# Order of the seam between the first and second product: loads, stores, bank copies and splits

## The chip, the cores and the metric

The kernel runs on one core of one Trainium2 chip. The metric is device time in microseconds (us) of one execution, as the median of several. Engine names are those of the profile: PE is TensorE, DVE VectorE, ACT ScalarE, POOL GpSimd, SP the engine that issues most transfers.

## The reference

A state-space convolution feeds a feed-forward layer with a routed side path, and the sum goes through a layer norm and a residual:

```python
y = irfft(rfft(u_m, n) * rfft(kernel, n))[..., :L] + u_m * D      # per batch and channel
hid = y * mask
h = relu(hid @ up_w) ** 2                     # 1024 -> 2048
shared = h @ down_w                           # 2048 -> 1024
moe = ((hid @ fc1_w) @ expert_w) * sum(top2(hid @ gate_w))
routed = moe @ fc2_w                          # 512 -> 1024
out = x + layernorm(shared + routed) * gamma + beta
```

x has 64 x 64 rows of 1024 float32. All matrix products are done in float16 pairs: a value is a high half plus a low half, and each product is high by high, high by low and low by high.

## The kernel before, in words

After a startup (scales, the convolution kernel, fc1 with expert folded into one matrix) the rows are worked in 8 blocks, B = 0 to 7, of 512 rows each. A block has a first product (hidden by up and by the folded routed weights, to a 2560-wide middle, cut in 10 units of 256 columns) and a second product (middle by down and fc2), each with Strassen's 7 products in place of 8. During a block's second product the PE program also holds the turns (transposes), convolutions and energies of the next block's four row groups, t = 4B+4 to 4B+7.

Block 0 is special, because the weights are not yet split and summed. Its first product runs straight from split stages: `first_unit(u)` (L1390 to L1411) for u = 0 to 9, 96 matmuls of 256 columns each, standard product of four quarters in four accumulators. Meanwhile the weight stream that all later stages read is prepared and stored to DRAM:

- A unit u of up is split into a high half (`split_high`, ACT, L1077) and a low half (`split_low`, DVE, L1601); SP stores it (`store_split`, L809, L810). Unit u on PE waits for `split_lo`. Units 0 to 4 are split before the seam, 5 to 9 in it.
- A unit d of down is loaded (`load_down`, SP, L819, 1 MB, two buffers by parity of d). `three_high` and `three_low` (ACT L1086/L1087, DVE L1605) split the products that take a quarter as it is; `store_three` (L826, L827) stores them. `four_diffs` (DVE, L1527 three times and L1621) forms the four differences in place, `four_high` and `four_low` (ACT L1098, DVE L1605) split them into one shared stage, and `store_four` (L833, L834, 768 and 256 KB) stores that. `four_high(d)` waits until `store_four(d-1)` has landed, because the stage is shared (d = 9 has another stage). `load_down(d+2)` waits for `four_low(d)`, as it overwrites its buffer.
- `take_unit(u)` on ACT copies the two banks of unit u (`take_bank`, L1122/L1124) and squares them (`first_squares`, L1129). PE's unit u waits for the banks of unit u-3.
- `hop_sums`, `hop_high`, `hop_low` (DVE L1527, L1700 to L1703; ACT L1176, L1180; DVE L1712) form the second product's operands of a pair p of units.

Each engine does this in the order that its function `down_pair(a, splits)` writes out by hand, for a = 0, 2, 4, 6; the pair 8 is written out separately on ACT and DVE. Pair 2 carries the splits 5 and 6, pair 4 the splits 7 and 8, pair 6 the split 9. All engines are strictly in order and are tied by semaphores alone.

The second product is `half_product(B, h)` (L1454 to L1482), h = 0 to 27: i = h // 4 is the Strassen product, g = h // 2 % 2 the row half, and part = h % 2 chooses weight group 14 + 2i + part (1280 KB each, `load_weights`, L879), waited for at g = 0. Before block 0's first half product PE waits for `take_unit(9)`'s two banks. Between half products stand, for block 0: turn(4,0) after h = 0, turn(4,1) after h = 1, convolve(4,0) after h = 2, convolve(4,1) after h = 3. turn(4,1) waits for `u_copy(4,0)` on ACT (L1026), and that for `four_low(9)`, as its buffer lies over a raw buffer of down; so does the convolution's slab, loaded by `next_slab(4)` (L120). convolve needs slab and u_copy(4,1).

SP's `load_weights(0, gi)` waits until the pieces it reads have landed in DRAM: for groups 14 to 16 the splits and all or part of the threes, and for group 16 the fours of the first half as well (L869 to L874). Group 17 waits for the fours of all units and for the half product h = 2, whose group it overwrites. `load_x(5)` on ACT waits for `x_low(4)` on DVE (L1539) and then issues two transfers of x; POOL's `mask_x(5)` (L959) waits for them.

Of the kernel before, what the change touches and what calls it, by code (L numbers as in the profile page):

```python
# [43 lines left out]
UNITS = 10  # L44
# [582 lines left out]
def main(nc, arena, k_dram, wst, x, up_w, down_w, fc2_w, ln_gamma, ln_beta, out,  # L627
         x_mask, mask, id16, ones16, ones32, gate, pair_scale, scales, rho, tau, amax, slab_in):
    s_up, s_w1, s_gate, s_down, s_fc2, s_q, s_aux, s_c, s_route, s_theta = (scales[:, k:k + 1] for k in range(10))
    with ExitStack() as ctx:  # L630
# [173 lines left out]
        def _(sp):  # L804
            def store_split(u):
                sp.wait_ge(split_lo, u + 1)
                at, k = first_row(u), (u + 1) % 5
                src = split_stage[k].rearrange("p b a m -> p b (a m)")
                sp.dma_start(wst.ap()[:, at:at + 7:6, :], src[:, 0:2, :]).then_inc(split_stored[k], 16)  # L809
                sp.dma_start(wst.ap()[:, at + 10:at + 11, :], src[:, 3:4, :]).then_inc(split_stored[k], 16)  # L810

            def load_down(d):
                if d >= 2:
                    sp.wait_ge(four_lo, d - 1)
                if is_routed(d):
                    c, src, far = d - ROUTED[0], fc2_w, 2
                else:
                    c, src, far = up_unit(d), down_w, KT
                sp.dma_start(down_raw[d % 2].rearrange("p (c h) m -> p c (h m)", c=2),  # L819
                             src.rearrange("(c p) m -> p c m", p=P)[:, c:c + far + 1:far, :]).then_inc(raw_in[d % 2], 16)  # L820

            def store_three(d):
                at = 70 + d
                sp.wait_ge(three_lo, d + 1)
                src = down_three[d % 2].rearrange("p b a m -> p b (a m)")
                sp.dma_start(wst.ap()[:, at:at + 1, :], src[:, 0:1, :]).then_inc(three_stored[d % 2], 16)  # L826
                sp.dma_start(wst.ap()[:, at + 30:at + 51:20, :], src[:, 1:3, :]).then_inc(three_stored[d % 2], 16)  # L827

            def store_four(d):
                at = 70 + d  # L830
                sp.wait_ge(four_lo, d + 1)
                src = four_stage(d).rearrange("p b a m -> p b (a m)")
                sp.dma_start(wst.ap()[:, at + 20:at + 61:20, :], src[:, 0:3, :]).then_inc(four_stored, 16)  # L833
                sp.dma_start(wst.ap()[:, at + 10:at + 11, :], src[:, 3:4, :]).then_inc(four_stored, 16)  # L834
# [17 lines left out]
            def load_weights(B, gi):  # L852
                n = GROUPS * B + gi
                before = group_before(n)
                if before is None:
                    if n < 17:
                        done = 6 + n - 14
                        sp.wait_ge(u0_prod, 2 * done + 2)
                        for u in (done - 1, done):
                            sp.wait_ge(split_stored[(u + 1) % 5], 64)  # L860
                    else:
                        sp.wait_ge(sum_stored, 48 * UNITS)
                else:
                    B0, m = divmod(before, GROUPS)
                    if m < 14:
                        sp.wait_ge(u_prod, 70 * (B0 - 1) + 5 * m + 5)
                    else:
                        sp.wait_ge(d_half, 28 * B0 + 4 * ((m - 14) // 2) + 3 + m % 2)
                if B == 0:  # L869
                    last = 4 if n % 2 == 0 else 9  # L870
                    sp.wait_ge(three_stored[0], 32 * (last // 2 + 1))
                    sp.wait_ge(three_stored[1], 32 * ((last + 1) // 2))
                    if gi >= 16:
                        sp.wait_ge(four_stored, 32 * (last + 1))  # L874
                if B == 1 and gi < 14:
                    sp.wait_ge(sum_stored, 48 * min(2 * ((5 * gi + 4) // 14) + 2, UNITS))
                at = 5 * gi
                s = group_slot(n)
                sp.dma_start(ring[:, s:s + 5, :], wst.ap()[:, at:at + 5, :]).then_inc(w_in[group_place(n)], 16)  # L879
# [25 lines left out]
            def down_pair(a, splits):  # L905
                store_three(a)
                store_three(a + 1)
                store_four(a)
                if a + 2 < UNITS:
                    load_down(a + 2)  # L910
                for u in splits[:1]:
                    store_split(u)
                for u in splits[1:]:
                    store_split(u)
                store_four(a + 1)
                if a + 2 < UNITS:
                    load_down(a + 3)

            down_pair(0, ())
            down_pair(2, (5, 6))  # L920
            down_pair(4, (7, 8))
            down_pair(6, (9,))
            load_weights(0, 14)
            down_pair(8, ())
            load_weights(0, 15)
            load_weights(0, 16)
            for gi in range(17, GROUPS):
                load_weights(0, gi)
                if gi in LATE_LOADS:
                    u = LATE_LOADS[gi]  # L930
                    if u > EARLY:
                        store_sum(u - 1)
                    load_late(u)
# [73 lines left out]
        def _(act):  # L1007
# [29 lines left out]
            def load_x(t):  # L1037
                if t >= 4:
                    act.wait_ge(x_lo, t - 1)
                elif t == 3:  # L1040
                    act.wait_ge(x_lo, 1)
                load_x_pair(act, x, x_buf(t)[0], t, x_buf(t)[1])
# [29 lines left out]
            def split_high(u):  # L1072
                k = (u + 1) % 5
                if u >= 5:
                    act.wait_ge(u0_prod, 2 * (u - 5) + 2)
                    act.wait_ge(split_stored[k], 32)
                act.activation(split_stage[k][:, :, 0, :], split_raw(u), ACT.Copy, scale=up_scale(u)).then_inc(split_hi, 1)  # L1077
# [11 lines left out]
            def four_high(d):  # L1089
                if d == UNITS - 1:  # L1090
                    act.wait_ge(u0_prod, 2 * UNITS)
                    act.wait_ge(split_stored[0], 64)
                elif d:
                    act.wait_ge(four_stored, 32 * d)
                else:
                    act.wait_ge(sum_stored, 48 * EARLY)
                act.wait_ge(four_diff, d + 1)
                act.activation(four_stage(d)[:, :, 0, :], down_raw[d % 2], ACT.Copy, scale=down_scale(d)).then_inc(four_hi, 1)  # L1098
# [157 lines left out]
            def down_pair(a, splits):  # L1256
                three_high(a)
                if a:
                    hop_high(0, a // 2 - 1, 1)
                three_high(a + 1)  # L1260
                four_high(a)
                take_unit(a)
                for u in splits[:1]:
                    split_high(u)
                four_high(a + 1)
                for u in splits[1:]:
                    split_high(u)
                take_unit(a + 1)

            for p in range(4):  # L1270
                if p:
                    hop_high(0, p - 1, 0)
                down_pair(2 * p, ((), (5, 6), (7, 8), (9,))[p])
            hop_high(0, 3, 0)
            three_high(8)
            hop_high(0, 3, 1)
            three_high(9)
            x_high(4)
            load_x(5)
            take_unit(8)  # L1280
            take_unit(9)
            hop_high(0, 4, 0)
            four_high(8)
            four_high(9)
            hop_high(0, 4, 1)
            next_slab(4)
            down_phase(0)
# [234 lines left out]
        def _(dve):  # L1522
# [91 lines left out]
            def four_diffs(d):  # L1614
                raw = down_raw[d % 2]
                b11, b12, b21, b22 = (raw[:, k, :] for k in range(4))
                dve.wait_ge(three_lo, d + 1)
                tt(b11, b12, b11, ALU.subtract)
                tt(b12, b22, b12, ALU.subtract)
                tt(b22, b22, b11, ALU.subtract)  # L1620
                dve.tensor_tensor(b21, b21, b22, ALU.subtract).then_inc(four_diff, 1)  # L1621
# [218 lines left out]
            def down_pair(a, splits):  # L1840
                three_low(a)
                four_diffs(a)
                if a:
                    hop_low(0, a // 2 - 1, 1)
                three_low(a + 1)
                four_low(a)
                if a == 0:
                    route_weights(0)
                for u in splits[:1]:
                    split_low(u)  # L1850
                four_diffs(a + 1)
                four_low(a + 1)
                for u in splits[1:]:
                    split_low(u)

            down_pair(0, ())
            hops_begin(0)
# [3 lines left out]
            hops_begin(1)  # L1861
            down_pair(4, (7, 8))
            hops_begin(2)
            down_pair(6, (9,))
            scale_x(4)
            hops_begin(3)
            three_low(8)
# [1 line left out]
            three_low(9)  # L1869
            x_low(4)  # L1870
            four_diffs(8)
            hop_low(0, 4, 0)
            four_diffs(9)
            four_low(8)
            hop_sums(0, 4)
            four_low(9)
# [69 lines left out]
```

## Time and profile before

| | us |
|---|---|
| median of 3 runs (lowest, highest) | 2045.17 (2044.56, 2049.83) |
| profiled execution | 2044.93 |
| its span (first to last instruction) | 2043.1 |
| mean granted TensorE clock | 0.956 |

The profile comes from the one profiled execution. Instruction times are in us from the span's start. Block 0's first product stands from 183 to 310 us, its second product from 324 to 479 us, and the seven other blocks behind it. A row of a timeline merges neighbouring instructions of one line; the bracket is the engine's idle time ahead of it and what ended it.

### The profile page before, as it was taken

How to read it: one execution, taken by the hardware profiler on the slowest of the kernel's cores; microseconds unless marked ns; L12 is line 12 of the kernel's file. 1: busy time of each engine (PE TensorE's matmuls, PEld its weight loads, DVE VectorE, ACT ScalarE, POOL GpSimd, SP SyncE). 2: the span in 40 equal slices, each digit the busy share in tenths (PEclk: the TensorE clock that was granted, in tenths of full speed). 3: DMA queues.
4: the chain of work that ended last, by engine and by line, in shares of the span. 5: the costliest groups of instructions: out<-in, count | busy, mean ns of one | idle time of the engine just before them, and what ended most of it. 6: DMA issues, size and time to landing. Idle time of an engine off the chain costs nothing. (4 is left out here: it accounts for less than half of the span.)

```text
span 2043.1 us, 31898 instructions
## 1 busy us (share of the span) xinstructions
PE 1826.6 (89%) x13512; PEld 1236.0 (60%) x13514; DVE 1225.0 (60%) x2024; ACT 693.5 (34%) x818; POOL 273.7 (13%) x207
## 2 busy tenths in 40 slices
PE   6647973989999999999999999999999999999991
PEld 3435861447855587557855786558755785568640
DVE  7589886546853478436943586447843684358404
ACT  5344564123442145213532234214521353223301
POOL 0012000110211102110311121110211031111101
PEclk9668986999999999999999999999999999999996
DMA  9546665879766466655766577646765576646642
GB/s 268 183 144 216 242 237 217 235 250 320 243 226 206 181 236 228 207 180 212 243 217 206 190 243 235 203 175 235 238 206 183 212 243 217 206 180 223 247 155 72
DMA packets 122785, 437.13 MB, mean 214 GB/s; under 512 B 15571, under 2 KB 42259, under 8 KB 95763
## 3 DMA queue, kind: packets, MB, share of 16 engines
q1 hardware_dynamic: 100978, 386.86, 54.2%
q10 hardware_dynamic: 21664, 48.24, 9.6%
q8 instruction: 106, 1.74, 0.3%
q14 instruction: 37, 0.30, 0.0%
HBM read 381.29 MB, written 53.77 MB: 213 GB/s over the span
## 5 line engine op out<-in xcount | busy, mean ns | idle before, releaser
L1479 PE MATMUL banks<-arena 128*128 128x512 f16 x3360 | 756.0, 381 | 39.1 <-DMA arena<-weight_stream 25.2
L1447 PE MATMUL banks<-arena 128*128 128x256 f16 x5880 | 650.2, 273 | 23.0 <-DVE arena L1668 20.5
L1447 PEld LDWEIGHTS banks<-arena 128*128 128x128 f16 x5880 | 572.1, 98 | 98.6 <-DVE arena L1668 18.8
L1479 PEld LDWEIGHTS banks<-arena 128*128 128x128 f16 x3360 | 322.9, 98 | 406.4 <-DMA arena<-weight_stream 25.6
L1781 DVE TENSOR_TENSOR arena<-banks,arena 128x512 f32<-128x512 f32 x80 | 55.2, 690 | 285.5 <-PE banks L1479 284.9
L985 POOL TENSOR_TENSOR arena<-arena 128x256 f32<-128x256 f32 x128 | 135.4, 1087 | 676.0 <-DMA arena<-in_x 653.0
L1712 DVE TENSOR_TENSOR arena<-arena 128x768 f16<-128x768 f32 (+1 forms) x160 | 187.8, 1215 | 19.3 <-ACT arena L1176 10.9
L1350 PE MATMUL wide_bank<-arena 128*128 128x512 f16 (+7 forms) x1344 | 175.4, 287 | 2.1 <-ACT arena L1026 2.1
L1668 DVE TENSOR_TENSOR arena<-banks,arena 128x512 f32<-128x512 f32 x175 | 120.7, 690 | 94.3 <-PE banks L1447 88.3
L1350 PEld LDWEIGHTS wide_bank<-arena 128*128 128x128 f16 x1344 | 118.3, 98 | 71.1 <-ACT arena L1026 2.6
L964 POOL TENSOR_TENSOR arena<-arena 128x512 f16<-128x512 f32 (+1 forms) x34 | 57.3, 1687 | 701.9 <-ACT arena L1061 353.3
L1551 DVE SCALAR_TENSOR_TENSOR arena<-wide_bank,mask 128x512 f32<-128x512 f32 x56 | 38.6, 690 | 157.2 <-PE wide_bank L1350 157.2
L1408 PE MATMUL banks<-arena 128*128 128x256 f16 x960 | 111.3, 281 | 13.4 <-DVE arena L1601 11.0
L959 POOL TENSOR_TENSOR arena<-arena,x_mask 128x1024 f32<-128x1024 f32 x31 | 76.1, 2455 | 333.1 <-DMA arena<-in_x 333.1
L1408 PEld LDWEIGHTS banks<-arena 128*128 128x128 f16 x960 | 96.5, 101 | 27.6 <-DVE arena L1601 11.6
L1527 DVE TENSOR_TENSOR arena<-arena 128x512 f32<-128x512 f32 x114 | 87.8, 771 | 37.9 <-ACT arena L1161 35.4
L1035 ACT ACTIVATE arena<-arena 128x1024 bf16<-128x1024 f32 x32 | 33.8, 1055 | 193.7 <-DVE arena L1551 193.7
L1184 ACT ACTIVATE ln<-ln 128x1 f32<-128x1 f32 x32 | 6.5, 203 | 271.3 <-DVE ln L1750 271.3
L1180 ACT ACTIVATE arena<-arena 128x1024 f16<-128x1024 f32 x80 | 79.8, 1047 | 24.0 <-DVE arena L1703 24.0
L1605 DVE SCALAR_TENSOR_TENSOR arena<-arena,scales 128x2048 f16<-128x2048 f32 (+2 forms) x40 | 67.9, 1726 | 23.3 <-ACT arena L1098 10.8
L1026 ACT ACTIVATE arena<-turn_bank 128x1024 f16<-128x1024 f16 x56 | 57.0, 1018 | 39.2 <-PE turn_bank L1335 36.5
L1176 ACT ACTIVATE arena<-arena 128x768 f16<-128x768 f32 x80 | 62.7, 831 | 19.8 <-DVE arena L1680 9.0
(218 smaller groups left out, 1518.4 us busy)
## 6 DMA issues: line engine op xcount, KB each, us to landing
arena<-weight_stream SPq DMA_DIRECT2D x210, 1280.0 KB, 6.0
arena<-k_padded ACTq DMA_DIRECT2D x62, 512.0 KB, 6.3
arena<-in_x SPq DMA_DIRECT2D x68, 256.0 KB, 4.8
arena<-in_L_ffn_down_w SPq DMA_DIRECT2D x16, 1024.0 KB, 6.7
out<-arena SPq DMA_DIRECT2D x64, 256.0 KB, 3.5
arena<-in_x ACTq DMA_DIRECT2D x60, 256.0 KB, 6.5
weight_stream<-arena SPq DMA_DIRECT2D x30, 512.0 KB, 3.3
arena<-in_L_ffn_up_w SPq DMA_DIRECT2D x26, 512.0 KB, 7.3
```

The source lines that it names most:

```text
L959: pool.tensor_tensor(buf, buf, x_mask[:, :], ALU.mult).then_inc(x_masked, 1)
L985: pool.tensor_tensor(xr[:, cols], xr[:, cols], beta[:, cols], ALU.add).then_inc(xb_done, 1)
L1176: act.activation(hops[:, u + s, 0:3, 0, :], Hq[:, s, 1:4, :], ACT.Copy).then_inc(hop_hi, 1)
L1180: act.activation(hops[:, u + s, 3:7, 0, :], Hq[:, s, 4:8, :], ACT.Copy).then_inc(hop_hi, 1)
L1350: ins = pe.matmul(o[:, d:KT, :], slab[:, j, ks, d * P:d * P + P], uT[:, ku, 0:KT - d, j * B_:j * B_ + B_], start=(d == ks == ku == 0), sto ...
L1408: ins = pe.matmul(acc, wt[:, 2 * n + q, a, k, :], ops[:, o, m, k, :], start=(q == k == j == 0), stop=(q == 1 and k == 3 and j == 2), skip_ ...
L1447: ins = pe.matmul(o, wt[:, a, k, :], ops[:, A_OP[i], m, k, :], start=(i < 3 and k == j == 0), stop=(k == 3 and j == 2), skip_group_check=True)
L1479: ins = pe.matmul(o, hops[:, u, A_OP[i], a, g * P:g * P + P], wt[:, m, :], start=(i < 3 and u == n == 0), stop=(u == UNITS - 1 and n == 2) ...
L1527: link(dve.tensor_tensor(o, a, b, op))
L1605: return dve.scalar_tensor_tensor(out=stage[:, :, 1, :], in0=raw, scalar=scale, in1=stage[:, :, 0, :], op0=ALU.mult, op1=ALU.subtract)
L1668: dve.tensor_tensor(Hq[:, :, dst, :], two_banks(b), Hq[:, :, src, :], ALU.add).then_inc(u_ev, 1)
L1712: ins = dve.tensor_tensor(hops[:, u + s, lo:hi, 1, :], Hq[:, s, lo + 1:hi + 1, :], hops[:, u + s, lo:hi, 0, :], ALU.subtract)
```

## The change

SP: in `down_pair`, load_down(a+2) goes ahead of store_four(a), and load_down(a+3) ahead of store_four(a+1), behind the stores of the splits. The last pair's fours are stored behind the loads of weight groups 15 and 16, where they were ahead of them. The split of unit 9 and its store go ahead of pair 6 on all three engines. On ACT and DVE both splits of a pair now stand together: on ACT ahead of four_high(a+1), on DVE behind four_diffs(a+1) and ahead of four_low(a+1). ACT issues load_x(5) after four_high(9), where it was ahead of take_unit(8). DVE does four_diffs(9) ahead of hop_low(0,4,0), where it was behind.

```diff
 SP
             def down_pair(a, splits):
                 store_three(a)
                 store_three(a + 1)
+                load_down(a + 2)
                 store_four(a)
-                if a + 2 < UNITS:
-                    load_down(a + 2)
-                for u in splits[:1]:
+                for u in splits:
                     store_split(u)
-                for u in splits[1:]:
-                    store_split(u)
+                load_down(a + 3)
                 store_four(a + 1)
-                if a + 2 < UNITS:
-                    load_down(a + 3)
...
-            down_pair(6, (9,))
+            store_split(9)
+            down_pair(6, ())
             load_weights(0, 14)
-            down_pair(8, ())
+            store_three(8)
+            store_three(9)
             load_weights(0, 15)
             load_weights(0, 16)
+            store_four(8)
+            store_four(9)
 ACT
                 take_unit(a)
-                for u in splits[:1]:
+                for u in splits:
                     split_high(u)
                 four_high(a + 1)
-                for u in splits[1:]:
-                    split_high(u)
                 take_unit(a + 1)
...
-                down_pair(2 * p, ((), (5, 6), (7, 8), (9,))[p])
+                if p == 3:
+                    split_high(9)
+                down_pair(2 * p, ((), (5, 6), (7, 8), ())[p])
...
             x_high(4)
-            load_x(5)
             take_unit(8)
             take_unit(9)
             hop_high(0, 4, 0)
             four_high(8)
             four_high(9)
+            load_x(5)
 DVE
-                for u in splits[:1]:
+                four_diffs(a + 1)
+                for u in splits:
                     split_low(u)
-                four_diffs(a + 1)
                 four_low(a + 1)
-                for u in splits[1:]:
-                    split_low(u)
...
-            down_pair(6, (9,))
+            split_low(9)
+            down_pair(6, ())
...
             four_diffs(8)
+            four_diffs(9)
             hop_low(0, 4, 0)
-            four_diffs(9)
             four_low(8)
```

## Rows read from the trace of the kernel before

**Rows 1.** The page: busy time by engine, share of the span.

```profile
PE 1826.6 (89%) x13512; PEld 1236.0 (60%) x13514; DVE 1225.0 (60%) x2024; ACT 693.5 (34%) x818; POOL 273.7 (13%) x207
```

**Rows 2.** Waits of PE: total us, times, longest.

```profile
PE banks L1479 <- DMA arena<-weight_stream: 25.2, 2, 19.1
PE banks L1479 <- issue: 13.9, 1, 13.9
```

**Rows 3.** Timeline of PE, 260 to 360 us: start, length, line, count [idle before].

```profile
297.77 12.21 PE L1408 MATMUL banks<-arena 128*128 128x256 f16 x96 [7.82 <-DVE arena L1601]
...
349.03 4.96 PE L1479 MATMUL banks<-arena 128*128 128x512 f16 x15 [19.15 <-DMA arena<-weight_stream]
354.27 3.40 PE L1479 MATMUL banks<-arena 128*128 128x512 f16 x15
...
357.51 3.10 PE L1350 MATMUL wide_bank<-arena 128*128 128x512 f16 x24
```

**Rows 4.** Timeline of SP, 234 to 340 us: issues of a load and two weight groups.

```profile
235.54 0.99 SPq L819 DMA_DIRECT2D arena<-in_L_ffn_down_w  x1
...
338.62 19.41 SPq L879 DMA_DIRECT2D arena<-weight_stream  x3
```

**Rows 5.** DMA issues, KB, us to landing: issued 235.5, 236.9, 246.4, 357.7 us.

```profile
arena<-in_L_ffn_down_w SPq DMA_DIRECT2D x1, 1024.0 KB, 7.9
...
weight_stream<-arena SPq DMA_DIRECT2D x1, 512.0 KB, 8.0
...
weight_stream<-arena SPq DMA_DIRECT2D x1, 512.0 KB, 2.8
...
arena<-weight_stream SPq DMA_DIRECT2D x1, 1280.0 KB, 5.8
```

**Rows 6.** Timeline of ACT, 210 to 340 us.

```profile
213.94 2.00 ACT L1098 ACTIVATE arena<-arena,scales 128x2048 f16<-128x2048 f32 x1 [5.97 <-DMA weight_stream<-arena]
...
320.25 1.26 ACT L1124 ACTIVATE arena<-banks,scales 128x512 f32<-128x512 f32 x2 [3.47 <-issue]
...
322.51 1.25 ACT L1124 ACTIVATE arena<-banks,scales 128x512 f32<-128x512 f32 x2
...
338.66 1.02 ACT L1026 ACTIVATE arena<-turn_bank 128x1024 f16<-128x1024 f16 x1 [1.37 <-issue]
```

**Rows 7.** Timeline of DVE, 205 to 340 us: ends of four_low and of splits.

```profile
205.76 2.35 DVE L1605 SCALAR_TENSOR_TENSOR arena<-arena,scales 128x2048 f16<-128x2048 f32 x1 [1.49 <-ACT arena L1098]
...
215.97 2.35 DVE L1605 SCALAR_TENSOR_TENSOR arena<-arena,scales 128x2048 f16<-128x2048 f32 x1 [2.95 <-ACT arena L1098]
...
230.38 4.20 DVE L1605 SCALAR_TENSOR_TENSOR arena<-arena,scales 128x512 f16<-128x512 f32 x3
...
244.03 2.35 DVE L1601 SCALAR_TENSOR_TENSOR arena<-arena,scales 128x2048 f16<-128x2048 f32 x1
...
260.13 4.20 DVE L1605 SCALAR_TENSOR_TENSOR arena<-arena,scales 128x512 f16<-128x512 f32 x3
...
274.58 2.34 DVE L1601 SCALAR_TENSOR_TENSOR arena<-arena,scales 128x2048 f16<-128x2048 f32 x1
...
289.34 4.25 DVE L1605 SCALAR_TENSOR_TENSOR arena<-arena,scales 128x512 f16<-128x512 f32 x3 [1.11 <-ACT arena L1087]
...
302.62 2.35 DVE L1605 SCALAR_TENSOR_TENSOR arena<-arena,scales 128x2048 f16<-128x2048 f32 x1 [2.13 <-ACT arena L1098]
...
335.18 2.35 DVE L1605 SCALAR_TENSOR_TENSOR arena<-arena,scales 128x2048 f16<-128x2048 f32 x1
```

**Rows 8.** Windows: length, busy PE, PEld, DVE, ACT, POOL; PEclk, DMA share, GB/s.

```profile
304.97:337.53 32.56, 11.04 (x69) 6.66 (x67) 27.67 (x37) 20.00 (x21) 2.13 (x1) 0.75 0.56 202
479.00:1300.00 821.00, 793.04 (x6084) 551.24 (x6085) 485.83 (x831) 278.17 (x346) 127.11 (x92) 1.00 0.66 219
```

**Rows 9.** Timeline of all engines, 376 to 383 us: DVE beside POOL.

```profile
376.79 5.82 DVE L1527 TENSOR_TENSOR arena<-arena 128x512 f32<-128x512 f32 x3
...
379.49 2.57 POOL L959 TENSOR_TENSOR arena<-arena,x_mask 128x1024 f32<-128x1024 f32 x1
```

## The prediction, made before the changed kernel was timed

> **What bounds the kernel now.** I read the page first, then the waits of PE, then one timeline for each engine over the seam, and last the landing times of single transfers. PE is busy 89% of the span [rows 1], and 97% of the 821 us behind the seam (793.04 of 821.00) at a clock of 1.00, its upper level of 2.4 GHz [rows 8]. All later blocks stand behind the seam in PE's order, so a microsecond won or lost there moves the end by as much, unless it is given back. Of PE's waits two stand in the seam: 19.1 us before a half product on the weight stream, and 13.9 us before the first one, put down to issue [rows 2]. The timeline of PE shows the long one: h = 1 starts at 349.03 and takes 4.96 us, its clock having fallen in the wait, where h = 2 takes 3.40 for the same 15 matmuls; convolve(4,0) starts at 357.51 [rows 3]. That 357.51 is my mark: whatever the changed kernel reaches there earlier is its gain.
>
> Why is h = 1 late? It needs weight group 15, and SP issues this at 338.62 [rows 4], behind the two last store_four, of which the second waits for four_low(9), ended at 335.18 + 2.35 = 337.53 [rows 7]. Group 15 reads no fours. So the order on SP alone holds a load back by some 15 us, and PE with it. The wait put down to issue is ACT's: take_unit(9)'s copies end at 322.51 + 1.25 = 323.76 [rows 6], when h = 0 starts. ACT stood 3.47 us before take_unit(8) over the issue of load_x(5) and what that waits for [rows 6].
>
> **What is late next.** With group 15 loaded right behind store_three(9), h = 1 goes early, but turn(4,1) behind it waits for u_copy(4,0), and that for four_low(9), which the old order hid. u_copy(4,0) starts at 338.66 and takes 1.02 [rows 6], so it ends 339.68 - 337.53 = 2.15 after four_low(9). So the question is when four_low(9) ends in the new order. I call F(d) the end of four_low(d) and work along DVE.
>
> **The price of loads ahead of stores.** four_high(a+1) waits until store_four(a) has landed. Before, four_low(0) ended at 208.11 (205.76 + 2.35) and four_high(1) started at 213.94, released by that store [rows 7, 6]: 5.83 us, with SP free. Now 1 MB of load_down(a+2) goes ahead in the same queue. What a store does behind such a load is in the trace: load_down(4), issued at 235.54, landed after 7.9 us, at 243.4, and store_split(5)'s 512 KB, issued at 236.87, took 8.0 us, until 244.9; the same store of unit 6 with no load ahead took 2.8 [rows 4, 5]. So a store waits for the load to go through. That is the step that speaks against the change. The Trainium skill's rule is the same (DMA: Bandwidth & Descriptors, Queues, rings and completion order: on each DMA engine the descriptors of a queue are taken in ring order); by it the edit that starts a load 1 us earlier delays the stage that the next four needs. The trace agrees, with 8.0 against 2.8 us.
>
> Size: a load alone. The 1280 KB group took 5.8 us [rows 5]; scaled to 1 MB with some 2 us taken as fixed (an estimate; the 512 KB store's 2.8 leaves little more), about 5.1. Behind it 1 MB of store: 512 KB, with 256 KB behind it, landed 1.5 to 2 us after the load, so 1 MB some 2.8. Sum 7.9 us from F(a) to four_high(a+1). Bounds: 5.7 if loads and stores run beside each other (the 5.83 seen, and elsewhere a little less, plus 1 us of issue), 9.2 if they add up with a gap as in the order store then load. I take 7.9. Then 2.0 us four_high and 2.35 us four_low [rows 6, 7]: F(a+1) = F(a) + 12.3, four times.
>
> Between these stands work that DVE does without a pause, by differences of rows of the old trace [all rows 7]:
> - F(1) to F(2): 230.38 + 4.20 - (215.97 + 2.35) = 16.26. No split in it.
> - F(3) to F(4): from the end of split_low(6), 246.38, to 264.33 = 17.95. Both splits now lie in the wait for the store (four_diffs 2.8 and two splits at 2.3 are 7.4, inside 7.9 + 2.0).
> - F(5) to F(6): from the end of split_low(8), 276.92, to 293.59 = 16.67, less the idle 1.11, as load_down(7) now comes earlier, plus split_low(9), 2.27: 17.83.
> - F(7) to F(9): DVE busy 27.67 between 304.97 and 337.53 [rows 8]. The rest, 4.9 us, was waiting, mostly for ACT's take_unit after load_x(5), and goes: ACT reaches four_high(9) some 4 us before DVE wants it.
>
> New F(9) = 208.11 + 4 x 12.3 + 16.26 + 17.95 + 17.83 + 27.67 = 337.0, against 337.53: the fours gain nothing in all, since what the loads ahead cost (near 3 us a pair) eats what the splits and the moved load_x(5) save. Nothing depends on their being earlier, though.
>
> **PE in the new order.**
> - split_low(7) is behind four_diffs(5): PE's unit 7 starts some 5 us later than before, at about 272. Unit 9 no longer waits: its split comes before pair 6, and the 7.82 us before unit 9 [rows 3] go. The first product ends near 305, not 310. No gain by itself, for h = 0 waits for ACT.
> - F(7) = 309.1 (old 304.97). ACT then copies and squares, runs hop_high(0,3,1) after hop_sums (to F(7) + 6.7), three_high(9) 1.6, x_high 1.1, take_unit(8) 2.3, take_unit(9)'s banks 1.2: F(7) + 12.9 = 322.0. h = 0 starts at 322.0 instead of 323.85. Group 14 lands about 12 us after F(7), as before, and is hidden, by 1 us only.
> - three_low(9) ends at F(7) + 12.5 = 321.6; its store lands by 325.3; group 15 takes 5.8 [rows 5], so 331.1. hop_low(0,4,0) is later by four_diffs(9), 2.8, and ends at 330.2: hidden behind group 15. h = 1 runs 331.1 to 336.1, slow as before.
> - u_copy(4,0) ends at 337.0 + 2.15 = 339.2. PE waits 3 us, then turn(4,1) and h = 2. After such a gap the clock has been down again each time: 4.96 in place of 3.40 [rows 3]. convolve(4,0) starts at 339.2 + 0.6 + 4.9 = 344.7. The slab, asked for at 337.1, lands within 6.4, at 343.5.
> - Group 16 lands before 338, group 17 is asked for at the end of h = 2 as before, and is wanted 13 us later as before.
>
> Gain: 357.51 - 344.7 = 12.8 us.
>
> **The moved read of x.** load_x(5) is issued at about 330 and lands at 335 to 338; POOL's mask_x(5), 2.1 us, ran at 324 before, beside an idle DVE. Now it may meet four_low(9) or hop_low(0,4,1). How DVE fares beside POOL: three differences took 5.82 us, with a POOL operation at 379.49 among them [rows 9], where three of 0.7 take 2.1. Bounds 0 to 2.1 us; I take 0.5, as four_low(9) is the only critical one and the load lands at its edge. The Trainium skill (SBUF — State Buffer, SBUF: two separate sides) calls the port of VectorE and GpSimd a lock held for the whole instruction; if it held here in full against four_low(9), the time would be 1.6 us above my forecast.
>
> Sum: 2044.93 - 12.8 + 0.5 = 2032.6 for the profiled execution. That stood 0.24 us under the median, so 2033 for the median. Each microsecond in the landing of a store behind a load counts four times in F(9), so the own range of this case is 2028 to 2039.
>
> **Rivals.**
> 1. Loads don't hold the stores back (5.7 in place of 7.9). Then F(9) = 337.0 - 8.8 = 328.2, u_copy(4,0) ends at 330.4, h = 1 has ended by 328, and convolve(4,0) starts at 336: 21 us gained, 2024. For: the load in the old order was slower than the bytes ask, so there is slack in the DMA engines. Against: 8.0 and 2.8 us.
> 2. The gain is given back in block 0's second product: PE stalls there on other groups of the stream (the 25.2 us in all of rows 2 are 19.1 and one more of 6.1), and with x, slab, late units and groups nearer together it may grow by 6 us or more. Against: each of these transfers is issued on an event of the same half product, so they move with PE. 2039, and at its worst no change.
> 3. Slower: the stores behind the loads decide. Place: four_high(1), (3), (5), (7). Price: F(9) later by 4 us for each us of landing. The mark of 357.51 is reached where F(9) + 2.15 + 5.5 = 357.5, F(9) = 349.9, that is 11.1 us from F(a) to four_high(a+1) in place of 7.9. With 12 us, as if stores of splits and x traffic came between too, the time is 2045 + 3.5 = 2048.5. For: the wait is on the last byte of both parts of the store. Against: the longest store in the seam before took 8.0, behind a load [rows 5].
> 4. Group 15 isn't late for its place in the order but for lack of bandwidth, so it is late again: against it, it took 5.8 us when alone. It would cost at most some 4 us before it shows, by 2037; it is part of my range.
>
> **Chances.** Forecast 0.64; rival 1 0.15; rival 2 0.13, half of it within 0.3% of no change; rival 3 0.08. A measurement here tells 0.3%, 6.1 us, from no change. Faster by more: 0.85; within: 0.08; slower: 0.07. The range reaches from 2025, most of the way to rival 1, to 2041, to hold rival 2's 2039.
>
> **What would show it.** Right: h = 1 of block 0 starts near 331 with little wait on the weight stream; a new wait of some 3 us before turn(4,1) on ACT L1026; four_high(1) at 216, not 214; F(9) within 2 us of 337; no wait before unit 9. Wrong: store_four landing in 5 us behind a load (rival 1); waits on the weight stream after 345 longer in sum than 6 us (rival 2); F(9) above 345 (rival 3). The forecast falls if convolve(4,0) starts outside 340 to 350, or if the end moves by another amount than convolve(4,0) does.

## The result, and where the profile after differs

| | before | changed |
|---|---|---|
| median of 11 runs each, us | 2044.56 | 2040.49 |
| lowest, highest | 2041.95, 2049.83 | 2037.62, 2046.22 |
| profiled execution, its span | 2044.93, 2043.1 | 2042.27, 2040.4 |
| convolve(4,0) starts (the mark) | 357.51 | 350.86 |

The ratio is 0.9977 with a 95% interval of 0.9967 to 0.9988: 4.7 us faster, between 2.5 and 6.7. The forecast was 2033, 12 us faster; 2040.49 lies at the upper end of the range of 2025 to 2041, and the gain is some 40% of the one forecast. The sign and the chain of waits held, one size did not. By the forecast's own measure, 6.1 us, this gain is not told from no change, an outcome to which it had given a chance of 0.08.

The page after, against [rows 1]:

```profile
span 2040.4 us, 31900 instructions
PE 1830.0 (90%) x13514; PEld 1234.6 (61%) x13514; DVE 1232.0 (60%) x2024; ACT 693.5 (34%) x818; POOL 273.7 (13%) x207
```

The timeline of PE over the seam, changed kernel, against [rows 3]:

```profile
274.34 33.59 PE L1408 MATMUL banks<-arena 128*128 128x256 f16 x288 [8.68 <-DVE arena L1601]
328.11 5.82 PE L1479 MATMUL banks<-arena 128*128 128x512 f16 x15 [20.18 <-DMA arena<-weight_stream]
...
337.22 4.70 PE L1479 MATMUL banks<-arena 128*128 128x512 f16 x15 [2.85 <-DMA arena<-weight_stream]
345.04 0.62 PE L1335 MATMUL turn_bank<-id,arena 128*128 128x128 f16 x8 [3.12 <-ACT arena L1026]
345.50 3.40 PE L1479 MATMUL banks<-arena 128*128 128x512 f16 x15
350.86 3.10 PE L1350 MATMUL wide_bank<-arena 128*128 128x512 f16 x24 [1.97 <-issue]
```

The shape is the forecast one. Units 7, 8 and 9 run as one stretch of 288 matmuls after one wait. The wait of 19.15 us before h = 1 is down to 2.85. The new wait stands before turn(4,1), for ACT L1026, and is 3.12 us. (The bracket before h = 0 names weight group 14, which landed at 316.56 + 11.0 = 327.6; take_unit(9)'s copies ended at 328.01 on ACT, so they were the later of the two, as forecast.) But everything is 6 us later than forecast: h = 1 at 337.2 for 331.1, convolve(4,0) at 350.9 for 344.7. DVE says why. Ends of four_low, changed kernel, against [rows 7] (F(0), F(1), F(2) with its three parts, F(3), F(4), F(5), F(6), F(7), F(9)):

```profile
204.42 2.35 DVE L1605 SCALAR_TENSOR_TENSOR arena<-arena,scales 128x2048 f16<-128x2048 f32 x1 [0.27 <-ACT arena L1098]
...
218.97 2.35 DVE L1605 SCALAR_TENSOR_TENSOR arena<-arena,scales 128x2048 f16<-128x2048 f32 x1 [7.29 <-ACT arena L1098]
...
233.38 4.20 DVE L1605 SCALAR_TENSOR_TENSOR arena<-arena,scales 128x512 f16<-128x512 f32 x3
...
248.93 2.35 DVE L1605 SCALAR_TENSOR_TENSOR arena<-arena,scales 128x2048 f16<-128x2048 f32 x1 [4.05 <-ACT arena L1098]
...
265.03 4.20 DVE L1605 SCALAR_TENSOR_TENSOR arena<-arena,scales 128x512 f16<-128x512 f32 x3
...
280.55 2.35 DVE L1605 SCALAR_TENSOR_TENSOR arena<-arena,scales 128x2048 f16<-128x2048 f32 x1 [4.01 <-ACT arena L1098]
...
296.39 4.20 DVE L1605 SCALAR_TENSOR_TENSOR arena<-arena,scales 128x512 f16<-128x512 f32 x3
...
312.58 2.35 DVE L1605 SCALAR_TENSOR_TENSOR arena<-arena,scales 128x2048 f16<-128x2048 f32 x1 [9.21 <-ACT arena L1098]
...
340.48 2.34 DVE L1605 SCALAR_TENSOR_TENSOR arena<-arena,scales 128x2048 f16<-128x2048 f32 x1
```

| stretch, us | forecast | measured |
|---|---|---|
| F(0) | 208.11 | 206.77 |
| F(0) to F(1), F(2) to F(3), F(4) to F(5), F(6) to F(7) | 12.3 each, 49.2 | 14.55, 13.70, 13.67, 14.34: 56.26 |
| F(1) to F(2), F(3) to F(4), F(5) to F(6), F(7) to F(9) | 16.26, 17.95, 17.83, 27.67 | 16.26, 17.95, 17.69, 27.89 |
| F(9) | 337.0 | 342.82 |
| F(9) to the mark | 7.7 | 8.04 |

The four stretches in which DVE works came out within 0.3 us. The four in which it waits for a store were 7.1 us too short in the forecast. ACT names the releaser in its timeline, four_high(1), (3), (5), (7) of the changed kernel, to be read against the first row of [rows 6]:

```profile
216.93 2.00 ACT L1098 ACTIVATE arena<-arena,scales 128x2048 f16<-128x2048 f32 x1 [10.30 <-DMA weight_stream<-arena]
...
246.90 2.00 ACT L1098 ACTIVATE arena<-arena,scales 128x2048 f16<-128x2048 f32 x1 [7.68 <-DMA weight_stream<-arena]
...
278.52 2.00 ACT L1098 ACTIVATE arena<-arena,scales 128x2048 f16<-128x2048 f32 x1 [7.55 <-DMA weight_stream<-arena]
...
310.54 2.00 ACT L1098 ACTIVATE arena<-arena,scales 128x2048 f16<-128x2048 f32 x1 [12.00 <-DMA weight_stream<-arena]
```

They start 10.16, 9.32, 9.29 and 9.95 us after F(a), where 7.9 was forecast. The DMA issues give the two parts. These are load_down(6), issued at 269.26, and the second part of store_four(4), issued at 270.20 (KB, us to landing), against [rows 5]:

```profile
arena<-in_L_ffn_down_w SPq DMA_DIRECT2D x1, 1024.0 KB, 6.6
...
weight_stream<-arena SPq DMA_DIRECT2D x1, 256.0 KB, 8.3
```

The load landed after 6.6 us, not 5.1, at 275.9; the store 2.6 us behind it, at 278.5.

### The profile page after: what moved, and what is told of

Same layout as the page of the kernel before. It is cut to its first block and busy times, and to the rows that moved or that the text cites. A ratio compares the mean times of both kernels' runs of the same rounds, so it can differ in the third digit from the quotient of the medians.

```text
span 2040.4 us, 31900 instructions
## 1 busy us (share of the span) xinstructions
PE 1830.0 (90%) x13514; PEld 1234.6 (61%) x13514; DVE 1232.0 (60%) x2024; ACT 693.5 (34%) x818; POOL 273.7 (13%) x207
## 5 line engine op out<-in xcount | busy, mean ns | idle before, releaser
L1712 DVE TENSOR_TENSOR arena<-arena 128x768 f16<-128x768 f32 (+1 forms) x160 | 194.8, 1258 | 15.2 <-ACT arena L1180 8.3
L1026 ACT ACTIVATE arena<-turn_bank 128x1024 f16<-128x1024 f16 x56 | 57.0, 1018 | 39.9 <-PE turn_bank L1335 37.2
L1176 ACT ACTIVATE arena<-arena 128x768 f16<-128x768 f32 x80 | 62.7, 831 | 19.5 <-DVE arena L1680 9.0
```

Of the source, the lines that this page charges most:

```text
L1176: act.activation(hops[:, u + s, 0:3, 0, :], Hq[:, s, 1:4, :], ACT.Copy).then_inc(hop_hi, 1)
L1712: ins = dve.tensor_tensor(hops[:, u + s, lo:hi, 1, :], Hq[:, s, lo + 1:hi + 1, :], hops[:, u + s, lo:hi, 0, :], ALU.subtract)
```

## The experiments

Theory S: 1 MB of load ahead holds each of four stores back, each store holds a four_high, and that chain, through F(9), sets the mark and the end. Its rival D: the stage is short of DMA volume in whatever order. All medians below are of 4 to 11 runs with runs of the kernel before between them on the same chip; ratios are to those. Differences to the changed kernel's 2040.49 go across such groups of runs, in which the kernel before stood at 2045.1 to 2045.5, against 2044.56 beside the changed one, so up to 1 us of them is not the kernel's.

**Undo the loads ahead alone.** Changed kernel, stores first again:

```diff
-                load_down(a + 2)
                 store_four(a)
+                load_down(a + 2)
...
-                load_down(a + 3)
                 store_four(a + 1)
+                load_down(a + 3)
```

> The changed kernel with one part undone: store_four(a) is issued ahead of load_down(a+2), and store_four(a+1) ahead of load_down(a+3), as before; splits, groups 15 and 16, load_x(5) and the differences stay changed. Theory S (the stores wait behind 1 MB of load, four times): four_high(1) starts 5.8 us after F(0) instead of 10.2, F(3) and F(5) follow F(2) and F(4) by DVE's own 9.7 us instead of 13.7, F(7) follows F(6) by 9.1 instead of 14.3; F(9) near 327 instead of 342.8, convolve(4,0) near 335 instead of 350.9, median 15 us under the changed kernel, about 2025. Rival D (the stage is held up by DMA volume whatever the order, the miss lies elsewhere): F(9) within 3 us of 342.8, median near 2040.

Measured: 2021.02, ratio 0.9887 (0.9874 to 0.9901). F(9) is 321.80 + 2.35 = 324.15, and the mark stands at 331.55, from the timelines of DVE and PE:

```profile
321.80 2.35 DVE L1605 SCALAR_TENSOR_TENSOR arena<-arena,scales 128x2048 f16<-128x2048 f32 x1
```
```profile
326.36 1.03 PE L1335 MATMUL turn_bank<-id,arena 128*128 128x128 f16 x8 [5.25 <-ACT arena L1026]
327.19 4.53 PE L1479 MATMUL banks<-arena 128*128 128x512 f16 x15
331.55 3.10 PE L1350 MATMUL wide_bank<-arena 128*128 128x512 f16 x24
```

Two lines on one queue are worth 19.5 us, over four times the gain of the whole change, and 4 us more than S said. The four stretches F(0) to F(1), F(2) to F(3), F(4) to F(5) and F(6) to F(7), 56.3 us in sum in the changed kernel, take 10.19, 9.58, 9.57 and 8.96 here: 18.0 us less. D falls: volume is the same here.

**One part on the kernel before: groups 15 and 16 ahead of the last fours.**

```diff
-            down_pair(8, ())
+            store_three(8)
+            store_three(9)
             load_weights(0, 15)
             load_weights(0, 16)
+            store_four(8)
+            store_four(9)
```

> The kernel before with one part of the change alone: weight groups 15 and 16 are issued behind store_three(9) and ahead of store_four(8) and store_four(9). Theory S: F(9) stays at 337.5, h = 1 starts near 330 instead of 349, PE then waits for u_copy(4,0) until 339.7, the slab lands by 345.5, convolve(4,0) starts at 345.5 to 346.5 instead of 357.5: median 11 to 12 us under before, about 2033, so below the changed kernel too. Rival D (the gain of this part is small because the groups share the DMA engines with the fours): no more than the 4 us of the whole change, 2040.

Measured: 2033.39, ratio 0.9946 (0.9934 to 0.9959). h = 1 runs right behind turn(4,0), and the wait has moved to turn(4,1), as forecast (timeline of PE; helper lines are 3 further down in this kernel):

```profile
327.83 3.40 PE L1482 MATMUL banks<-arena 128*128 128x512 f16 x15
337.94 1.03 PE L1338 MATMUL turn_bank<-id,arena 128*128 128x128 f16 x8 [6.71 <-ACT arena L1029]
338.77 5.67 PE L1482 MATMUL banks<-arena 128*128 128x512 f16 x15
344.28 3.10 PE L1353 MATMUL wide_bank<-arena 128*128 128x512 f16 x24
```

This part alone brings what the forecast gave to the whole, 12 us.

**One part on the kernel before: loads ahead of stores.** The edit is the first diff the other way round.

> The kernel before with one part of the change alone: load_down(a+2) ahead of store_four(a), load_down(a+3) ahead of store_four(a+1). Theory S: each of the four four_high(a+1) starts 3 to 4.4 us later, 14 us in sum, less 1 to 2 us of waits for loads that shrink; F(9) near 350, and as group 15 still stands behind the last fours, convolve(4,0) near 370: median 12 us over before, about 2057. Rival D: loads ahead cost nothing, 2044 within 3 us.

Measured: 2060.5, ratio 1.0079 (1.0066 to 1.0091), 15 us slower, 3 more than S said. F(9) is 349.55, the mark 369.74. four_high(3) waited 9.84 us for the store (timeline of ACT):

```profile
246.26 2.00 ACT L1098 ACTIVATE arena<-arena,scales 128x2048 f16<-128x2048 f32 x1 [9.84 <-DMA weight_stream<-arena]
```

So the change holds a part that gains 12 us and a part that loses 15 to 19.5. The rest must come from the grouped splits, four_diffs(9) and the moved load_x(5): stores first (all of the change but the loads ahead) is 12.4 us under groups alone. F(9) - F(0) is 118.1 there against 128.1, of which 4.9 us lie between F(7) and F(9). No run has the grouped splits of units 5 to 8, or four_diffs(9), by themselves.

**Unit 9's split back in pair 6.** On ACT and DVE `(9,)` in pair 6 again, and store_split(9) between the two fours.

> The changed kernel with the split of unit 9 put back into pair 6, behind four_diffs(7), where it lies in DVE's wait for store_four(6). Theory S: F(5) to F(6) is 2.3 us shorter (one split_low), all behind it follows: F(9) 340.5, convolve(4,0) 348.5, median 2.3 us under the changed kernel, about 2038; unit 9 on PE waits again, 3 us or more, and costs nothing. Rival: PE's first product decides, and the median rises by those 3 us or more.

Measured: 2037.91, ratio 0.9963 (0.9949 to 0.9976), an interval that overlaps the changed kernel's 0.9967 to 0.9988. PE waited 5.41 us before unit 9 and nothing came of it; the mark stands at 348.92, and counted from F(0) it is 2.3 us earlier. A low half done inside a wait is free, one done in the chain of DVE costs its 2.3 us. By the mark, the part of the change that ended PE's visible wait before unit 9 was a small loss.

**The two together.**

> The changed kernel with stores ahead of loads again and with unit 9's split back in pair 6. Theory S: DVE waited 3.83 us for store_four(6) with stores first, so one split_low of 2.3 us fits in: F(9) 321.9 instead of 324.2, convolve(4,0) 329.3 instead of 331.6, median 2 us under the kernel with stores first alone, about 2019. PE's unit 9 then waits some 3 us for its split. Rival: unit 9's wait reaches the first half product, and the time stays at 2021 or rises.

Measured: 2019.29, ratio 0.9869 (0.9851 to 0.9887), mark 329.03, where 329.3 was expected. The 1.7 us under the kernel with stores first are within what the medians scatter, the mark is not.

**The price by bytes.** In the changed kernel load_down(2) to load_down(9) bring 512 KB.

```diff
+                n = 1 if d >= 2 else 2
-                ...rearrange("p (c h) m -> p c (h m)", c=2), ...[:, c:c + far + 1:far, :]
+                ...rearrange("p (c h) m -> p c (h m)", c=2)[:, 0:n, :], ...[:, c:c + far * (n - 1) + 1:far, :]
```

> The changed kernel, where load_down(d) for d = 2 to 9 brings only its first 512 KB of 1 MB (the second half of the buffer keeps old values, so the product is not the reference's); everything else, the order too, as in the changed kernel. Theory S (the store waits until the load ahead of it has gone through, so its landing goes by the bytes ahead): four_high(1), (3), (5), (7) start 2 to 2.4 us earlier each (10.2, 9.3, 9.3, 10.0 become 7 to 8), F(9) about 9 us earlier, near 334, median 9 us under the changed kernel, 2031. Rival (a load ahead costs a fixed time, such as a turn from reads to writes): within 1 us each, 2038 to 2040.

Measured: 2027.87, ratio 0.9919 (0.9899 to 0.9939), 12.6 us under the changed kernel where 9 was said. four_high starts 6.94, 6.87, 6.79 and 6.94 us after F(a). DMA issues of load_down(8) and the last part of store_four(6):

```profile
arena<-in_L_ffn_down_w SPq DMA_DIRECT2D x1, 512.0 KB, 4.3
...
weight_stream<-arena SPq DMA_DIRECT2D x1, 256.0 KB, 6.0
```

With no load ahead it was 4.48 to 5.80 (stores first), with 512 KB 6.9, with 1 MB 9.3 to 10.2. The price goes by the bytes ahead, with about 2.8 us for the second 512 KB; the rival of a fixed turn falls.

**Queue or volume.** load_down(a+2) on ACT's own queue, ahead of four_high(a+1), at the same time as SP's store (the comments in this cut are not in the code).

```diff
+                load_down_act(a + 2)      # ACT: waits for four_lo, then the same transfer
                 four_high(a + 1)
...
-                load_down(a + 2)          # SP
                 store_four(a)
```

> The changed kernel with load_down(a+2) issued by ACT in its own queue, ahead of four_high(a+1), instead of by SP ahead of store_four(a); load_down(a+3) stays on SP ahead of store_four(a+1). Same bytes at nearly the same time, another queue. Rival Q (order within one queue is what holds the store): the store shares the DMA engines with the load packet by packet and lands 6 to 7.5 us after F(a) instead of 9.3 to 10.2, F(9) some 10 us earlier, median near 2030. Rival V (the volume of 2 MB is what counts, in whatever queue): four_high starts unchanged, median 2040.

Measured: 2035.06, ratio 0.9942 (0.9927 to 0.9958), half way between Q and V. four_high starts 9.29, 9.17, 7.91 and 7.71 us after F(a). DMA issues of pair 4, load_down(6) and the second part of store_four(4):

```profile
arena<-in_L_ffn_down_w ACTq DMA_DIRECT2D x1, 1024.0 KB, 7.0
...
weight_stream<-arena SPq DMA_DIRECT2D x1, 256.0 KB, 7.4
```

A separate queue doesn't free the store; it shares. four_high starts 9.7 us after F(a) on average with the load ahead in one queue, 8.5 with it beside in another and 4.9 with the store first, so of the 4.8 us only 1.2 go with the shared queue. With the store first, the last part of store_four(4) took 4.0 us (DMA issues, stores first):

```profile
weight_stream<-arena SPq DMA_DIRECT2D x1, 256.0 KB, 4.0
```

There the load was also issued 0.9 us behind the store's first part. No run issued it that late on the other queue, so the place in the queue and the head start are not told apart.

**The size of the load.** Two runs on why the load took 6.6 us where 5.1 was estimated. First, other rows, 8 KB contiguous for each partition:

```diff
-                             src.rearrange("(c p) m -> p c m", p=P)[:, c:c + far + 1:far, :]).then_inc(raw_in[d % 2], 16)
+                rows = down_w[256 * (d % 8):256 * (d % 8) + 256, :].rearrange("(p r) m -> p r m", r=2)
```

> The changed kernel, where every load_down brings 1 MB as one contiguous row of 8 KB for each partition instead of two rows of 4 KB (other rows of down_w, so the product is not the reference's). It asks why a load of 1 MB took 6.4 to 6.9 us to land where 5.1 was estimated from the 1280 KB group with its rows of 10 KB. If the length of rows sets the rate: the load lands after 5.2 to 5.6 us, four_high(a+1) starts 1.2 us earlier each, median 5 us under the changed kernel, 2035. If not: landing within 0.3 us of before, 2040.

Measured: 2041.1, ratio 0.9978 (0.9966 to 0.999). The load landed after 6.3 to 7.6 us. Row length isn't it. Second, nothing behind the load:

```diff
                 load_down(a + 2)
+                sp.wait_ge(raw_in[a % 2], 16 * (a // 2 + 2))
                 store_four(a)
```

> The changed kernel, where SP waits for load_down(a+2) to have landed before it issues store_four(a). It measures a load of 1 MB with nothing behind it, the term estimated at 5.1 us; behind it a store alone, which took 4.6 to 5.8 us from its issue in the kernel with stores first. Theory M (with a store right behind it the load shares the DMA engines, and takes 6.7 for that reason): the load lands after 5 to 5.5 us, four_high(a+1) starts at F(a) + 9.7 to 10.5, within 0.7 us of the changed kernel, median 2040 to 2043. Theory N (a load of these bytes takes 6.7 us by itself): the load lands after 6.4 to 6.9 us, four_high(a+1) starts at F(a) + 11.3 to 12, F(9) 8 us later, median 2048.

Measured: 2040.97, ratio 0.9972 (0.9959 to 0.9985), as theory M said; N's 2048 falls. DMA issues of load_down(8) and of the last part of store_four(6), which now starts after it has landed:

```profile
arena<-in_L_ffn_down_w SPq DMA_DIRECT2D x1, 1024.0 KB, 5.2
...
weight_stream<-arena SPq DMA_DIRECT2D x1, 256.0 KB, 3.7
```

The load alone lands after 5.1, 5.2, 5.0 and 5.2 us. The estimate of a load alone was right; a load with a store right behind it isn't alone. four_high starts 9.24, 9.46, 10.81 and 9.39 us after F(a), three of them under the 9.7 to 10.5 that M gave, as the store alone took 4.1 to 4.2 us in three cases. So to hold the store until the load had landed cost nothing against issuing both at once.

**The moved read of x undone.** load_x(5) ahead of take_unit(8), in the changed kernel.

> The changed kernel with load_x(5) put back ahead of take_unit(8) on ACT. ACT then waits for x_low(4), at 328.4, and runs take_unit(8), take_unit(9), hop_high(0,4,0) and four_high(8) 4 to 5 us later; DVE wants four_high(8) at 335.7 and it would end at 337 to 338: F(9) 1.5 to 2.5 us later, convolve(4,0) with it, median near 2042. In exchange mask_x(5) runs before 340, and hop_low(0,4,1) takes 2.4 us instead of 4.3, which is not on the path. Rival (the moved read gives nothing): 2040 within 1 us.

Measured: 2043.8, ratio 0.9987 (0.9975 to 0.9999), more than the 2042 expected. F(7) to F(9) is 30.22 us for 27.89, so the moved read takes 2.3 us out of this stretch, in which DVE had 4.9 us of waits before. The whole is less sure: the mark counted from F(0) moved by 1.2 us and the median by 3.3, and the intervals of the two ratios overlap.

**One step further.** On the best kernel so far, DVE does four_low(9) ahead of hop_sums(0,4), and ACT issues next_slab(4) and does u_copy(4,0) ahead of hop_high(0,4,1).

> The kernel with stores first and unit 9's split in pair 6 (2019.3), and two more steps: DVE does four_low(9) ahead of hop_sums(0,4), and ACT issues next_slab(4) and does u_copy(4,0) ahead of hop_high(0,4,1). F(9) 2.6 us earlier (318.8 instead of 321.4), u_copy(4,0) and the slab with it, convolve(4,0) 2.6 us earlier, at 326.5: median 2016.7. Rival: the slab lands as late as 8 us after its issue, as in the changed kernel, so convolve(4,0) comes at 327.5 and the gain is 1.5 us.

Measured: 2018.55, ratio 0.9868 (0.9845 to 0.9892). F(9) is 2.5 us earlier against F(0), but the slab took 8.8 us to land beside store_four(9), both issued at 320.2 (DMA issues):

```profile
weight_stream<-arena SPq DMA_DIRECT2D x1, 768.0 KB, 8.6
arena<-k_padded ACTq DMA_DIRECT2D x1, 512.0 KB, 8.8
```

The mark came 1.1 us earlier against F(0), as the rival said; the medians differ by 0.7 us, which they can't tell from none. The slab is what comes last now.

**All runs in one view.** F(0) moves by up to 3 us from one profile to the next, before anything that the change touches in the fours. Counted from F(0), the mark and the median go together:

| kernel | mark - F(0) | median | difference |
|---|---|---|---|
| before (21 runs beside the last three) | 149.40 | 2045.54 | 1896.1 |
| changed | 144.09 | 2040.49 | 1896.4 |
| loads ahead alone | 163.80 | 2060.50 | 1896.7 |
| groups alone | 136.62 | 2033.39 | 1896.8 |
| stores first | 125.50 | 2021.02 | 1895.5 |
| split 9 back | 141.80 | 2037.91 | 1896.1 |
| both | 122.58 | 2019.29 | 1896.7 |
| slab first | 121.46 | 2018.55 | 1897.1 |
| half load | 132.06 | 2027.87 | 1895.8 |
| load on ACT | 139.23 | 2035.06 | 1895.8 |
| 8 KB rows | 143.81 | 2041.10 | 1897.3 |
| store after landing | 143.81 | 2040.97 | 1897.2 |
| x read back | 145.32 | 2043.80 | 1898.5 |

Over a spread of 42 us the last column holds within 3 (1895.2 for the kernel before with the 11 runs of the first table), so to within 3 us nothing won at the mark is given back later. In the single profiles it looked otherwise: the mark moved by 6.65 us and the span by 2.7. Of the 6.65, 1.34 is F(0). Of the 3.95 between the two, 2.8 arise in one later block (between 943 and 1165 us of the kernel before). For 1.7 of them the same wait was followed by a lower clock in one profile and not in the other; the rest was not looked into. Timeline of PE, before and then changed (turn, then the half product behind it):

```profile
1033.01 0.62 PE L1335 MATMUL turn_bank<-id,arena 128*128 128x128 f16 x8 [2.49 <-ACT arena L1026]
```
```profile
1028.62 0.62 PE L1335 MATMUL turn_bank<-id,arena 128*128 128x128 f16 x8 [2.58 <-ACT arena L1026]
1029.07 5.09 PE L1479 MATMUL banks<-arena 128*128 128x512 f16 x15
```

Windows over the second of these, before (1031 to 1041) and changed (1026 to 1036), granted clock 1.00 against 0.83:

```profile
1031.00:1041.00 10.00, 7.99 (x54) 4.54 (x55) 6.25 (x10) 4.62 (x6) 3.07 (x1) 1.00 0.80 307
```
```profile
1026.00:1036.00 10.00, 7.42 (x36) 3.46 (x36) 5.65 (x9) 5.22 (x6) 2.61 (x1) 0.83 0.68 255
```

Such a fall costs 5.09 - 3.40 = 1.7 us where it comes. These two profiles don't show what decides whether it comes.

## Why the forecast was right in its way and wrong in its size

Of its own signs three came: four_high(1) near 216 (216.93), no wait before unit 9, some 3 us before turn(4,1). Three did not: h = 1 near 331 (337.22), F(9) within 2 us of 337 (342.82), convolve(4,0) inside 340 to 350 (350.86). By the last one the forecast falls, as it had said. Its other condition, an end that moves by what convolve(4,0) moves by, is broken too in the single profiles (2.7 us against 6.65), and holds to within 3 us in the medians of the table above.

- *The wait before h = 1 is SP's order.* Held: 19.15 us became 2.85, and this edit alone gave 12 us.
- *Next comes u_copy(4,0), by F(9).* Held: PE waited 3.12 us for ACT L1026, 2.16 us after F(9) (2.15 said).
- *DVE's stretches between the fours.* Held within 0.3 us each.
- *Loads ahead hold the stores.* The sign held in every run, and a store with a load ahead was late each time. That one queue makes it wait was only part of it, as the load on ACT's queue showed. The failed step is the size, "Sum 7.9 us from F(a) to four_high(a+1)". It added the 5.1 us of a load alone and 2.8 us of store. A load alone does take 5.1 us (5.0 to 5.2 measured), but with the store right behind it the load takes 6.4 to 6.9, and the store ends 2.6 to 3.5 us after: 9.3 to 10.2 in all. The upper bound, 9.2, "if they add up with a gap as in the order store then load", was the nearer one, and even it was passed. The four stretches came out 2.3, 1.4, 1.4 and 2.0 us too long, 7.1 in all; F(9) was 5.8 us late, as F(0) stood 1.3 us earlier in this profile. The text said that each microsecond counts four times, and then gave the term a range that was too narrow. The rule of the Trainium skill weighed there (DMA: Bandwidth & Descriptors, Queues, rings and completion order: descriptors of a queue are taken in ring order) fits the sign. But the load is not whole before the store begins: it took 6.4 to 6.9 us with a store queued behind it and 5.0 to 5.2 without. The same page says in its section Two DMAs through the same engine are not ordered that descriptors start in order but are pipelined. That fits the overlap; no run here shows that it is the cause.
- *The clock after PE's wait before turn(4,1).* Missed: h = 2 took 3.40 us, where 4.9 was said. The slab missed the other way: 7.9 us to land, not 6.4, beside store_four(9) issued at the same time, and convolve(4,0) waited 1.97 us. The two errors cancelled to 0.3 us.
- *The moved x.* mask_x(5) ran at 343.27 beside hop_low(0,4,1), which took 4.3 us; with the read moved back, and POOL done before, it took 2.35. four_low(9) kept its 2.34, so the 0.5 us allowed for it were nil. The forecast put most of the 4.9 us of waits between F(7) and F(9) on the read; they do go, but only 2.3 of them come back with it.
- *A slip in the sum.* F(7) is put at 309.1, where the same terms add up to 309.35. It moved h = 0 and group 15 by 0.25 us and the mark by nothing, as F(9) was added up apart.
- *Rivals.* 1 (stores not held) fell by the first three runs. 2 (given back later) fell by the table. 3 (the stores decide) had the right place and price and came to 9.3 to 10.2 of the 11.1 us that it needed. In the kernel with that part alone, where group 15 still stands behind the last fours, it does decide, 15 us slower. 4 (group 15 late for bandwidth) fell: it landed after 5.6 us.

What the forecast didn't do is to ask its own sum what each part is worth alone. It had F(9) at 337.0 against 337.53, and wrote that the loads ahead eat what the other parts save. By its own near 3 us a pair, F(9) would be near 325 without them, and convolve(4,0) some 12 us earlier. With stores first F(9) came at 324.15.

## What to carry to other kernels

Ahead of a wait that gates the chain, the store that releases it goes first in its queue, and the prefetch behind it: here the load landed some 1.4 us later by that and each store 4.4 to 5.4 us earlier. Where a cost stands in a chain that repeats, its error is multiplied by the repeats, so it wants a row of the very pair (load with store behind), and else a range as wide as the bounds times the repeats. When a change is a bundle, add up each part alone; a part that the sum prices at a loss is a candidate to leave out, and the order that wins is often the old one there and the new one elsewhere.

## What the runs showed of the hardware that was not expected

- A load of 1 MB took 5.0 to 5.2 us alone and 6.4 to 6.9 with a store of 1 MB issued 0.4 us behind it on the same queue. Both together took 9.3 to 10.2 us; one after the other, with SP waiting in between, 9.2 to 10.8; the store first, the store 4.5 to 5.8, and the load 7.5 to 8.6 from the same start.
- With the load issued at the same time on a second queue the store took 7.7 to 9.3 us; issued first on the load's own queue, 0.9 us ahead, 4.5 to 5.8.
- The last 256 KB of store_four(0) and store_four(6) in the changed kernel landed after 9.0 us each, those of store_four(2) and store_four(4) after 8.3, in the same order of issue. Why is open, and was not tried.
- A wait of PE of 2.49 us was followed by the upper clock level and one of 2.58 us by the lower one, in the same place of two executions, and, in another place, one of 3.12 us by the upper one again (granted clock 1.00 from 345.04 to 348.90). The length of the wait alone doesn't say it.
